# A two-layer decoder on one core: the quantised part's context chain moved beside the causal attention, its weights beside the small feed-forward

## The chip, the cores and the metric

The kernel runs on one NeuronCore of one Trainium2 chip. Its engines are PE (TensorE, matmuls, with the weight loads shown apart as PEld), DVE (VectorE), ACT (ScalarE), POOL (GpSimd) and SP (SyncE, here it only issues DMAs). They run side by side and wait for each other by semaphores. The metric is the device time of one execution in microseconds. The kernel before takes 1736.43 us (median of three runs, 1734.52 to 1740.67).

## The reference

`x` has 128 sequences of 64 tokens with 128 features, `ctx_768` 128 sequences of 64 tokens with 96 features. Six sublayers are added to `x`, each on its layer norm (the ones that matter here in code, the others in words):

```python
x = x + L0_attn(layernorm(x))            # attention, 16 heads, relative bias after the softmax, own norm
x = x + L0_xattn(layernorm(x), ctx)      # attention to the context
x = x + L0_ffn(layernorm(x))             # the small feed-forward: 64 units of 16
x = x + L1_attn(layernorm(x))            # causal attention, 16 heads of 8, alibi slopes
x = x + L1_xattn(layernorm(x), ctx)      # the quantised part, below
x = x + L1_ffn(layernorm(x))             # mixture of experts, 2 of 16 and 2 shared

def bitnet_linear(x, W, b):
    w_scale = max(mean(abs(W)), 1e-5)
    qW = sign(W) * (abs(W) > 0.5 * w_scale)             # ternary weights
    i_scale = max(max(abs(x)), 1e-8) / 127              # one number for the whole tensor
    qx = clip(round(x / i_scale), -128, 127)
    return einsum('...i,oi->...o', qx, qW) * (w_scale * i_scale) + b

vis = bitnet_linear(ctx, W_d2v, b_d2v)                  # the context chain
image_embeds = bitnet_linear(vis, W_img, b_img)
fused = bitnet_linear(text, W_txt, b_txt)               # text = layernorm(x)
for Wa, ba in ((W_att0, b_att0), (W_att1, b_att1)):
    kv = bitnet_linear(image_embeds, Wa, ba)
    k = concat(kv, kv)
    fused = fused + 0.1 * softmax(fused @ k.T / sqrt(128)) @ k
avg_img = mean(image_embeds over the sequence)
h = relu(bitnet_linear(concat(fused, avg_img), W_f1, b_f1))
return bitnet_linear(h, W_f2, b_f2)
```

The context chain (`vis`, `image_embeds`, the average, and the quantised `image_embeds`) depends on the context and the weights alone, not on `x`. Each `bitnet_linear` in it needs a maximum over the whole input before its first element can be quantised.

## The kernel before, in words

All of `x` stays in SBUF (`sb_x`), in 64 tiles of 128 tokens. `sb_G1` holds the transposed context, `sb_G3` and `sb_G2` hold what each stage needs. PSUM is eight banks. The stages run one after the other, each in one or more `nc.Block`s with a barrier behind each; `next_phase` frees the semaphores. In the quantised part even small steps are blocks of their own.

**Attention** (`attention`, lines 98 to 475; it serves all three attentions). A loop over steps `s` from -6 to 69 is unrolled for every engine. In each step PE runs `score` of tile s (L184, in the causal layer also L188 for mask and slopes), `turn_p` of tile s-1 (L198, the transposed probabilities), `mix` of tile s-2 (L214), `turn_y` and `project_out` of tiles s-3 and s-4 (L233, L237), and one operation of a coming quad of four tiles in bank 6 (`FB`): `turn` (L148) when s is 2 modulo 4, then `keys` (L158), `queries` (L153) and `values` (L167) in the next three steps. ACT copies bank 6 out at the beginning of its next step (L278, L298, L286, L315), takes the exponent (L321), and copies y (L326). DVE takes the maximum and subtracts (L366, L369), then adds to x and scales (L391, L377, L379) and takes statistics (L395). POOL normalises the tokens of the next quad (L442, four instructions), which waits for the turn of the quad before it, and adds the output bias (L451). SP spreads the keys with 16 small DMAs in a quad.

**Small feed-forward** (`shrink_ffn`). Quads of 512 tokens go through a pipeline of 25 steps. ACT's eight rectified banks (L655) and PE's products (L610, L619) alternate; DVE copies and splits; POOL normalises (L718) and adds the bias (L725), up to a quad ahead.

**Quantised part** (`bitnet`). `weights_to_ternary` (L738) sums, reduces over the partitions on POOL (L777), and makes seven ternary weights. Then, in blocks of their own: the maximum of the context (L1039), `input_scale` (L780: maximum, all-reduce on POOL L798, scales), `quantise` (L801: ACT rounds 1024 columns by adding a large constant, L810, DVE subtracts it again, L825), `bit_linear` (L829: product L838, scale and bias on ACT L847, maximum on DVE L856), and the same for `img`; the average (L1055); another `quantise`. Only then does the text start (`turn_x`, L1084).

## Time and profile before

| what | value |
|---|---|
| median of three runs | 1736.43 us |
| the profiled execution, its own time | 1734.26 us |
| its span | 1732.5 us |
| PE busy | 1402.6 us (81%) |
| DVE busy | 1290.7 us (74%) |
| ACT busy | 790.2 us (46%) |
| POOL busy | 364.4 us (21%) |

The profile cuts the span into 40 slices; the slices from about 1086 to 1240 us show PE at 0 to 5 tenths and its clock at 5, which is the beginning of the quantised part:

```profile
PE   4999996089999959978999999034577467899998
DVE  4899998848888857764777777678699788465654
PEclk9999998599999979999999999555699579799999
```

Each digit is a tenth of busy time in 43 us, or for PEclk a tenth of the full clock. Read down a column: where PE's digit is 9, PE sets the pace; where all digits are small or middling, the engines wait for each other.

### The profile page before, as it was taken

How to read it: one execution, taken by the hardware profiler on the slowest of the kernel's cores; microseconds unless marked ns; L12 is line 12 of the kernel's file. 1: busy time of each engine (PE TensorE's matmuls, PEld its weight loads, DVE VectorE, ACT ScalarE, POOL GpSimd, SP SyncE). 2: the span in 40 equal slices, each digit the busy share in tenths (PEclk: the TensorE clock that was granted, in tenths of full speed). 3: DMA queues.
4: the chain of work that ended last, by engine and by line, in shares of the span. 5: the costliest groups of instructions: out<-in, count | busy, mean ns of one | idle time of the engine just before them, and what ended most of it. 6: DMA issues, size and time to landing. Idle time of an engine off the chain costs nothing. (4 is left out here: it accounts for less than half of the span.)

```text
span 1732.5 us, 45661 instructions
## 1 busy us (share of the span) xinstructions
PE 1402.6 (81%) x18544; PEld 915.6 (53%) x18544; DVE 1290.7 (74%) x2613; ACT 790.2 (46%) x1191; POOL 364.4 (21%) x397
## 2 busy tenths in 40 slices
PE   4999996089999959978999999034577467899998
PEld 2677774057777733335777777002255124466665
DVE  4899998848888857764777777678699788465654
ACT  1554554345555528743444443264644247333331
POOL 2122210532222048503222220000210000322200
PEclk9999998599999979999999999555699579799999
DMA  5000001100010000000000000000000000224243
GB/s 225 20 19 20 20 19 50 31 12 18 19 21 18 17 1 1 1 1 11 18 17 18 17 18 8 0 0 0 1 3 2 1 0 2 51 61 115 72 116 87
DMA packets 25270, 48.97 MB, mean 28 GB/s; under 512 B 7280, under 2 KB 8304, under 8 KB 24432
## 3 DMA queue, kind: packets, MB, share of 16 engines
q1 hardware_dynamic: 25072, 46.14, 10.7%
q8 instruction: 148, 2.42, 0.6%
q14 instruction: 50, 0.41, 0.1%
HBM read 29.59 MB, written 4.72 MB: 20 GB/s over the span
## 5 line engine op out<-in xcount | busy, mean ns | idle before, releaser
L366 DVE TENSOR_REDUCE sb_ring<-banks 128x16 f32<-128x1024 f32 x192 | 234.8, 1223 | 96.9 <-PE banks L188 52.3
L321 ACT ACTIVATE sb_ring<-banks 128x1024 f32<-128x1024 f32 x192 | 196.8, 1025 | 206.1 <-PE banks L198 206.1
L442 POOL TENSOR_SCALAR sb_ring<-sb_x,sb_mean,sb_rstd 128x128 f32<-128x128 f32 x180 | 142.8, 806 | 490.1 <-PE banks L148 490.1
L369 DVE TENSOR_TENSOR sb_ring<-banks,sb_ring 128x1024 f32<-128x1024 f32 x192 | 235.1, 1225 | 6.6
L214 PE MATMUL banks<-sb_ring 128*64 128x18 f32 x6144 | 213.1, 212 | 3.4 <-DVE sb_ring L379 3.3
L214 PEld LDWEIGHTS banks<-sb_ring 128*64 128x64 f32 x6144 | 195.0, 138 | 32.9 <-issue 32.1
L198 PE MATMUL banks<-sb_pack_first,sb_ring 128*128 128x128 f32 x1536 | 206.4, 277 | 1.4 <-DVE sb_ring L369 1.4
L198 PEld LDWEIGHTS banks<-sb_pack_first,sb_ring 128*128 128x128 f32 x1536 | 167.5, 140 | 51.1 <-issue 48.5
L184 PE MATMUL banks<-sb_G,sb_ring 32*64 32x256 f32 x3072 | 132.0, 399 | 12.3 <-DVE sb_ring L369 12.0
L655 ACT ACTIVATE sb_G<-banks,sb_pack_rest 128x512 f32<-128x512 f32 x128 | 88.8, 780 | 44.3 <-PE banks L610 42.8
L141 PE MATMUL banks<-sb_pack_first 128*128 128x512 bf16 x156 | 43.7, 434 | 78.4 <-PEq L72 78.4
L1399 ACT ACTIVATE sb_ring<-banks 128x512 f32<-128x512 f32 x80 | 47.8, 597 | 130.0 <-PE banks L1348 130.0
L1463 DVE TENSOR_TENSOR sb_G<-banks,sb_ring 128x512 f32<-128x512 f32 x80 | 55.3, 691 | 60.3 <-PE banks L1349 35.6
L184 PEld LDWEIGHTS banks<-sb_G,sb_ring 32*64 32x64 f32 x3072 | 44.9, 129 | 92.5 <-DVE sb_ring L369 47.4
L1348 PE MATMUL banks<-sb_G,sb_pack_rest 128*128 128x512 f32 x160 | 87.5, 630 | 0.1
L1498 POOL TENSOR_SCALAR sb_ring<-sb_x,sb_mean,sb_rstd 128x128 f32<-128x128 f32 x56 | 45.4, 823 | 186.1 <-PE banks L1325 109.1
L1349 PE MATMUL banks<-sb_G,sb_pack_rest 128*128 128x512 f32 x160 | 84.3, 609 | 0.0
L315 ACT ACTIVATE sb_ring<-banks 64x512 f32<-64x512 f32 x96 | 61.0, 635 | 41.5 <-PE banks L167 40.7
L718 POOL TENSOR_SCALAR sb_ring<-sb_x,sb_mean,sb_rstd 128x128 f32<-128x128 f32 x64 | 61.4, 971 | 71.6 <-SPq L586 59.0
L1356 PE MATMUL banks<-sb_pack_rest,sb_G 128*128 128x128 f32 x640 | 74.2, 274 | 2.6 <-DVE sb_G L1456 2.6
L1356 PEld LDWEIGHTS banks<-sb_pack_rest,sb_G 128*128 128x128 f32 x640 | 73.0, 192 | 4.7 <-DVE sb_G L1456 2.8
L391 DVE TENSOR_TENSOR sb_x<-banks,sb_x 128x128 f32<-128x128 f32 x128 | 37.3, 292 | 48.2 <-ACT sb_ring L326 36.0
(228 smaller groups left out, 2534.4 us busy)
## 6 DMA issues: line engine op xcount, KB each, us to landing
sb_G<-scratch_comb SPq DMA_DIRECT2D x64, 256.0 KB, 6.8
sb_G<-sb_ring SPq DMA_DIRECT2D x720, 16.0 KB
sb_x<-in_x SPq DMA_DIRECT2D x8, 512.0 KB, 8.1
out_x<-sb_x SPq DMA_DIRECT2D x8, 512.0 KB, 8.0
sb_G<-in_ctxT SPq DMA_DIRECT2D x4, 768.0 KB, 9.4
sb_G<-in_pack_early SPq DMA_DIRECT2D x1, 2688.0 KB, 15.5
sb_pack_rest<-in_pack_rest SPq DMA_DIRECT2D x1, 2399.5 KB, 20.7
scratch_comb<-sb_ring SPq DMA_DIRECT2D x8, 64.0 KB
```

Source lines behind the costliest of these rows:

```text
L184: mm = pe.matmul(ps[r][64 * b:64 * b + 64, 0:256], lhsT=qT[h, g % 2, n:n + 64], rhs=km[h, g % 2, :, n:n + 64], start=True, stop=not causal)
L198: mm = pe.transpose(ps[4 + c // 4][:, P * (c % 4):P * (c % 4) + P], sx[:, t % 2, P * c:P * c + P], sb["ident"][:])
L214: mm = pe.matmul(OB[h, 2 * VW * c:2 * VW * c + 2 * VW], lhsT=pt[:, t % 2, P * c + 64 * b:P * c + 64 * b + 64], rhs=vb[:, g % 2, j, b, c, : ...
L321: act.activation(pt[:, t % 2, :].rearrange("p (g n) -> p g n", g=2), sb["banks"][:, 4:6, :], ACT.Exp).then_inc(s_exp, 1)
L366: dve.tensor_reduce(out=nmx[:, t % 2, :].rearrange("p (g h) -> p g h", g=4), in_=scores, axis=AX.X, op=ALU.max).then_inc(s_max, 1)
L369: dve.tensor_tensor(heads(sx[:, t % 2, :]), scores, nmx[:, t % 2, :].rearrange("p (g h) -> p g h", g=4) .unsqueeze(3).to_broadcast([P, 4, ...
L442: ins = pool.tensor_scalar(xn[:, j, :], x[:, t, :], sb["mean"][:, t:t + 1], sb["rstd"][:, t:t + 1], ALU.subtract, ALU.mult)
L655: act.activation(hid[:, g % 2, c, :], EB[c % 4][:, :], ACT.Relu, bias=sb["b_1"][:, c:c + 1], scale=sb["w_1"][:, c:c + 1]).then_inc(s_hid, 1)
L718: ins = pool.tensor_scalar(xn[:, g % 2, j, :], x[:, t, :], sb["mean"][:, t:t + 1], sb["rstd"][:, t:t + 1], ALU.subtract, ALU.mult)
L1348: pe.matmul(ps[a][:, :], lhsT=sb["w_gate"][:, c, :], rhs=hT[:, tokens(g)], start=True, stop=True).then_inc(s_gate, 1)
L1349: pe.matmul(ps[a + 1][:, :], lhsT=sb["w_up"][:, c, :], rhs=hT[:, tokens(g)], start=True, stop=True).then_inc(s_up, 1)
L1356: mm = pe.matmul(DB[g % 2][:, P * j:P * j + P], lhsT=hid[:, g % 2, c, P * j:P * j + P], rhs=sb["w_down"][:, c, :], start=(c == 0), stop=(c ...
```

## The change

The ten blocks of the context chain and the block of the weights leave the quantised part. Their work is put into two earlier stages:

- The **small feed-forward** gets, on DVE at the end of a step (`beside`): the sums of the weights (steps 1 to 7), the maximum of one 512-column chunk of the context in each of the steps 3 to 18, the scales (step 10), one ternary weight a step (11 to 17), the maximum of the maxima (20) and the context's scale (23). POOL gets an all-reduce behind its quad 9 and one at its end.
- The **causal attention** gets the chain in three passes n = 0, 1, 2 of 16 chunks, 21 steps apart (`CHAIN`). In step s ACT rounds chunk i at the end of its step (`round_ctx`), POOL subtracts the constant (`quantise_ctx`), in step s+1 PE multiplies between `score` and `turn_p` into bank 6 (`ctx_product`, which first waits until bank 6 has been copied out) and ACT moves the result back to `sb_G1` (`move_ctx`), in step s+2 DVE takes the maximum. Pass 2 quantises for the attention to the image and averages on DVE, without a product. Between the passes stands an all-reduce on POOL and the scales on DVE. The quantising of the context, which DVE did before, is POOL's now. PE's operation on the coming quad waits until ACT has moved the product out of bank 6.

On POOL in the causal attention, the rows below stand in its queue, from the block's entry. L451 and L543 are the output bias, L442 and L534 the normalising of a quad. Before:

```order
L451 TENSOR_TENSOR sb_x<-sb_x,sb_pack_rest 128x512
L442 TENSOR_SCALAR sb_ring<-sb_x,sb_mean,sb_rstd 128x128 x4
L451 TENSOR_TENSOR sb_x<-sb_x,sb_pack_rest 128x512
L442 TENSOR_SCALAR sb_ring<-sb_x,sb_mean,sb_rstd 128x128 x4
L451 TENSOR_TENSOR sb_x<-sb_x,sb_pack_rest 128x512
```

Now, from the last chunks of pass 0 to the first ones of pass 1 (L555 is `quantise_ctx`; an ISA row with tensors is the all-reduce, one without stands where POOL goes from one kind of work to the other):

```order
L555 TENSOR_SCALAR sb_G<-sb_G 96x512 x4
L534 TENSOR_SCALAR sb_ring<-sb_x,sb_mean,sb_rstd 128x128 x4
L543 TENSOR_TENSOR sb_x<-sb_x,sb_pack_rest 128x512
L555 TENSOR_SCALAR sb_G<-sb_G 96x512 x2
L534 TENSOR_SCALAR sb_ring<-sb_x,sb_mean,sb_rstd 128x128 x4
L543 TENSOR_TENSOR sb_x<-sb_x,sb_pack_rest 128x512
L559 ISA
L559 ISA sb_amaxall<-sb_amax 128x1
L555 ISA
L555 TENSOR_SCALAR sb_G<-sb_G 128x512
L534 TENSOR_SCALAR sb_ring<-sb_x,sb_mean,sb_rstd 128x128 x4
L543 TENSOR_TENSOR sb_x<-sb_x,sb_pack_rest 128x512
```

Between two quads' normalising there are now four chunks, and the first of the four, the one that ACT rounds in the step of PE's `turn`, stands behind the normalising and the bias that this turn releases.

On PE in the causal attention, the steps of tiles 3 and 4, before:

```order
L184 MATMUL banks<-sb_G,sb_ring 64x256 x8
L188 MATMUL banks<-sb_alibi,sb_row_of 128x256 x4
L198 MATMUL banks<-sb_pack_first,sb_ring 128x128 x8
L214 MATMUL banks<-sb_ring 64x18 x16
L233 MATMUL banks<-sb_pack_first,sb_ring 128x128
L158 MATMUL banks<-sb_ring,sb_pack_rest 128x512
```

and now:

```order
L202 MATMUL banks<-sb_G,sb_ring 64x256 x8
L206 MATMUL banks<-sb_alibi,sb_row_of 128x256 x4
L219 MATMUL banks<-sb_G,sb_t_d2v 128x512
L228 MATMUL banks<-sb_pack_first,sb_ring 128x128 x8
L244 MATMUL banks<-sb_ring 64x18 x16
L263 MATMUL banks<-sb_pack_first,sb_ring 128x128
L176 MATMUL banks<-sb_ring,sb_pack_rest 128x512
```

The product (L219) is new between the scores and the transpose of the probabilities; nothing else changed its place.

The diff, cut to its core:

```diff
@@ attention @@
+    ctx, qimg = sb["G1"], sb["G2"][:].bitcast(BF16)[:, 0:TOK]
+    rnd = sb["G3"][:, 4096:5120].rearrange("p (r n) -> p r n", r=2)
+    qc = sb["G3"][:, 5120:5632].bitcast(BF16).rearrange("p (r n) -> p r n", r=2)
-    FIRST, LAST = -6, 6
+    FIRST, LAST, CHAIN = -6, 6, NG + 5
+    def chunk(s, lag):
+        for n in range(3):
+            i = s - lag - CHAIN * n
+            if causal and 0 <= i < NG:
+                return n, i
+        return None, None
+    def scaled(s):
+        return s // CHAIN if causal and s >= 0 and s % CHAIN == NG + 2 and s // CHAIN < 2 else None
@@ PE @@
+            def front_free(s):
+                for lead, moved in ((6, s_ht), (5, s_k), (4, s_q), (3, s_v)):
+                    g = quad(s - 1, lead)
+                    if g is not None:
+                        pe.wait_ge(moved, g + 1)
+            def ctx_product(n, i):
+                rows = CTX if n == 0 else P
+                pe.wait_ge(s_cq, NG * n + i + 1)
+                pe.matmul(FB[:, :], lhsT=sb["t_d2v" if n == 0 else "t_img"][0:rows, 0:P], rhs=qc[0:rows, i % 2, :],
+                          start=True, stop=True).then_inc(s_cp, 1)
             def program(s):
-                for lag, do in ((0, score), (1, turn_p)):
-                    t = tile(s, lag)
-                    if t is not None:
-                        do(t)
+                t = tile(s, 0)
+                if t is not None:
+                    score(t)
+                n, i = chunk(s, 1)
+                if n in (0, 1):
+                    front_free(s)
+                    ctx_product(n, i)
+                t = tile(s, 1)
+                if t is not None:
+                    turn_p(t)
...
+                if n in (0, 1):
+                    pe.wait_ge(s_ce, NG * n + i + 1)
                 for lead, do in ((6, turn), (5, keys), (4, queries), (3, values)):
@@ ACT: move_ctx after the front copy, round_ctx at the end of the step @@
+            def round_ctx(n, i):
+                rows = CTX if n == 0 else P
+                after(act, s_cs, 3 * n)
+                after(act, s_cq, NG * n + i - 1)
+                if n:
+                    act.wait_ge(s_ce, NG * n)
+                act.activation(rnd[0:rows, i % 2, :], ctx[0:rows, tokens(i)], ACT.Identity, bias=sb["roundc"][0:rows, 0:1],
+                               scale=sb["inv"][0:rows, 0:1]).then_inc(s_cr, 1)
+            def move_ctx(n, i):
+                w = WS["d2v" if n == 0 else "img"]
+                act.wait_ge(s_cp, NG * n + i + 1)
+                act.activation(ctx[:, tokens(i)], FB[:, :], ACT.Identity, bias=sb["bb_d2v" if n == 0 else "bb_img"][:, 0:1],
+                               scale=sb["osc"][:, w:w + 1]).then_inc(s_ce, 1)
@@ DVE: at the end of the step @@
+                n, i = chunk(s, 2)
+                if n in (0, 1):
+                    ctx_max(n, i)
+                elif n == 2:
+                    ctx_average(i)
+                n = scaled(s)
+                if n is not None:
+                    dve.wait_ge(s_cm, (NG + 1) * n + NG)
+                    dve.tensor_reduce(out=sb["amax"][:], in_=sb["stat"][:], axis=AX.X, op=ALU.max).then_inc(s_cm, 1)
+                n = scaled(s - 2)
+                if n is not None:
+                    ctx_scale(n)
@@ POOL @@
+            def quantise_ctx(s):
+                n, i = chunk(s, 0)
+                if n is not None:
+                    rows = CTX if n == 0 else P
+                    out = qimg[:, tokens(i)] if n == 2 else qc[0:rows, i % 2, :]
+                    pool.wait_ge(s_cr, NG * n + i + 1)
+                    if n < 2:
+                        after(pool, s_cp, NG * n + i - 1)
+                    pool.tensor_scalar(out, rnd[0:rows, i % 2, :], ROUND, 127.0, ALU.subtract, ALU.min).then_inc(s_cq, 1)
+                n = scaled(s)
+                if n is not None:
+                    pool.wait_ge(s_cm, (NG + 1) * (n + 1))
+                    pool.partition_all_reduce(sb["amaxall"][:], sb["amax"][:], P, bass.bass_isa.ReduceOp.max).then_inc(s_call, 1)
             for g in range(NG):
                 if g:
                     normalise(g)
                 if not plain:
                     add_bias(g)
+                for s in range(4 * g - 10, 4 * g - 6):
+                    quantise_ctx(s)
+            for s in range(4 * NG - 10, NT):
+                quantise_ctx(s)
@@ shrink_ffn, DVE, at the end of each step @@
+            def beside(s):
...
+                if 1 <= s <= len(names):
+                    weight_sum(names[s - 1])
+                if 3 <= s < 3 + NG:
+                    ctx_max(s - 3)
+                if s == 10:
+                    weight_scales()
+                if 11 <= s < 11 + len(names):
+                    ternary(s - 11, names[s - 11])
+                if s == 4 + NG:
+                    dve.wait_ge(s_cmax, NG)
+                    dve.tensor_reduce(out=sb["amax"][:], in_=sb["stat"][:], axis=AX.X, op=ALU.max).then_inc(s_cmax, 1)
+                if s == 7 + NG:
+                    ctx_scale()
@@ shrink_ffn, POOL @@
             for g in range(NG):
                 normalise(g)
                 add_bias(g)
+                if g == 9:
+                    pool.wait_ge(s_sum, len(WS))
+                    pool.partition_all_reduce(sb["wall"][:], sb["wsum"][:], P, bass.bass_isa.ReduceOp.add).then_inc(s_all, 1)
+            pool.wait_ge(s_cmax, NG + 1)
+            pool.partition_all_reduce(sb["amaxall"][:], sb["amax"][:], P, bass.bass_isa.ReduceOp.max).then_inc(s_call, 1)
@@ bitnet @@
-    weights_to_ternary(nc, sb, sem)
     with nc.Block() as block:
         @block.vector
         def _(dve):
-            dve.tensor_reduce(out=sb["stat"][0:CTX, 0:1], in_=ctxT[0:CTX, :], axis=AX.X, op=ALU.max,
-                              apply_absolute_value=True)
-    input_scale(nc, sb, sem, "ctx", "d2v")
-    quantise(nc, sb, sem, "ctx", ctxT, qa, CTX)
-    bit_linear(nc, sb, ps, sem, "vis", "d2v", "bb_d2v", qa, sb["G3"], CTX)
-    input_scale(nc, sb, sem, "vis", "img")
-    quantise(nc, sb, sem, "vis", sb["G3"], qb)
-    bit_linear(nc, sb, ps, sem, "img", "img", "bb_img", qb, sb["G1"])
-    input_scale(nc, sb, sem, "img", "att0")
...
-    quantise(nc, sb, sem, "img", sb["G1"], qa)
+            dve.memset(sb["stat"][:], 0.0)
     turn_x(nc, sb, ps, sem, "text")
```

## Rows read from the trace of the kernel before

**Rows 1.** Windows, causal attention and removed stretch: busy us by engine, clock, DMA share, GB/s.

```profile
802.00:1071.00 269.00, 265.81 (x4459) 200.16 (x4458) 209.37 (x362) 128.57 (x195) 57.23 (x65) 1.00 0.08 17
1089.50:1183.24 93.74, 17.78 (x32) 3.35 (x32) 67.93 (x109) 49.14 (x56) 1.57 (x4) 0.50 0.00 0
```

**Rows 2.** Timeline, DVE, removed stretch: start us, length us, instruction, idle before and releaser.

```profile
1089.50 0.06 DVE L745 MEMSET sb_wsum<- 128x7 f32 x1 [0.34 <-PEq L72]
...
1104.03 8.68 DVE L1039 TENSOR_REDUCE sb_stat<-sb_G 96x1 f32<-96x8192 f32 x1 [0.54 <-PEq L742]
...
1183.24 2.14 DVE L552 TENSOR_SCALAR sb_ring<-sb_x,sb_mean,sb_rstd 128x128 f32<-128x128 f32 x8 [0.33 <-PEq L805]
```

**Rows 3.** Timeline, all engines, one quad of the causal attention.

```profile
899.78 1.04 PE L198 MATMUL banks<-sb_pack_first,sb_ring 128*128 128x128 f32 x8
...
902.38 0.28 ACT L326 ACTIVATE sb_ring<-banks 128x128 f32<-128x128 f32 x1 [0.50 <-PE banks L237]
...
904.20 1.04 PE L198 MATMUL banks<-sb_pack_first,sb_ring 128*128 128x128 f32 x8
...
906.80 0.28 ACT L326 ACTIVATE sb_ring<-banks 128x128 f32<-128x128 f32 x1 [0.50 <-PE banks L237]
...
908.62 1.04 PE L198 MATMUL banks<-sb_pack_first,sb_ring 128*128 128x128 f32 x8
...
911.23 0.28 ACT L326 ACTIVATE sb_ring<-banks 128x128 f32<-128x128 f32 x1 [0.50 <-PE banks L237]
...
912.32 1.28 ACT L315 ACTIVATE sb_ring<-banks 64x512 f32<-64x512 f32 x2 [0.81 <-PE banks L167]
...
913.27 1.04 PE L198 MATMUL banks<-sb_pack_first,sb_ring 128*128 128x128 f32 x8
...
915.67 0.60 PE L148 MATMUL banks<-sb_pack_first,sb_ring 128*128 128x128 f32 x4
...
916.38 3.13 POOL L442 TENSOR_SCALAR sb_ring<-sb_x,sb_mean,sb_rstd 128x128 f32<-128x128 f32 x4 [13.00 <-PE banks L148]
...
917.27 1.04 PE L198 MATMUL banks<-sb_pack_first,sb_ring 128*128 128x128 f32 x8
...
919.60 1.27 POOL L451 TENSOR_TENSOR sb_x<-sb_x,sb_pack_rest 128x512 f32<-128x512 f32 x1
```

**Rows 4.** Timeline, DVE, two steps of the small feed-forward.

```profile
688.03 0.75 DVE L693 TENSOR_SCALAR sb_ring<-banks,sb_pack_rest 128x512 f32<-128x512 f32 x1 [1.53 <-PE banks L628]
...
695.69 0.75 DVE L693 TENSOR_SCALAR sb_ring<-banks,sb_pack_rest 128x512 f32<-128x512 f32 x1 [1.53 <-PE banks L628]
```

**Rows 5.** Timeline, all engines, around POOL's all-reduces and its return to additions.

```profile
1211.29 0.15 DVE L788 TENSOR_SCALAR sb_isc<-sb_amaxall 128x1 f32<-128x1 f32 x1 [0.48 <-POOL sb_amaxall L798]
...
1236.32 6.44 PE L945 MATMUL banks<-sb_pack_first 128*128 128x512 bf16 x20 [4.25 <-PEq L1548]
...
1243.36 3.18 POOL L1025 TENSOR_TENSOR sb_x<-sb_x,sb_pack_rest 128x512 f32<-128x512 f32 x3 [32.10 <-issue]
...
1358.37 0.15 DVE L788 TENSOR_SCALAR sb_isc<-sb_amaxall 128x1 f32<-128x1 f32 x1 [6.24 <-POOL sb_amaxall L798]
```

**Rows 6.** Timeline, PE, two bf16 products of 512 columns.

```profile
1432.55 0.38 PE L1213 MATMUL banks<-sb_G,sb_t_f 128*128 128x512 bf16 x1
1432.77 0.38 PE L1214 MATMUL banks<-sb_qavg,sb_t_f 128*128 128x512 bf16 x1
```

**Rows 7.** Groups by form, ACT: count, busy us, mean ns, idle before.

```profile
L1156 ACT ACTIVATE sb_ring<-sb_G,sb_roundc,sb_inv 128x512 f32<-128x512 f32 x16 | 12.7, 810 | 44.1 <-PEq L1548 22.2 <-DVE sb_G L1163 21.9
```

**Rows 8.** Groups by form, POOL.

```profile
L442 POOL TENSOR_SCALAR sb_ring<-sb_x,sb_mean,sb_rstd 128x128 f32<-128x128 f32 x180 | 142.8, 806 | 490.1 <-PE banks L148 490.1
...
L1025 POOL TENSOR_TENSOR sb_x<-sb_x,sb_pack_rest 128x512 f32<-128x512 f32 x16 | 17.6, 1134 | 32.1 <-issue 32.1
```

**Rows 9.** Timeline, PE, the start of the causal attention.

```profile
792.99 1.92 PE L158 MATMUL banks<-sb_ring,sb_pack_rest 128*128 128x512 f32 x2 [0.69 <-ACT sb_ring L278]
```

**Rows 10.** Window, the same place.

```profile
794.00:797.00 3.00, 3.00 (x9) 0.90 (x8) 0.00 (x0) 0.69 (x1) 2.92 (x4) 0.57 0.00 1
```

More of the change, by code:

```diff
@@ L337, in program @@
                         do(g)
+                n, i = chunk(s, 1)
+                if n in (0, 1):
+                    move_ctx(n, i)
                 t = tile(s, 1)
@@ new lines, in ternary @@
+            def ternary(i, n):
+                k = CTX if n == "d2v" else P
+                w, width = slice(WS[n], WS[n] + 1), sb["b_" + n].shape[1]
+                dve.wait_ge(s_thr, 1)
+                dve.tensor_scalar(sb["wtmp"][0:k, 0:width], sb["b_" + n][0:k, :], sb["wnthr"][0:k, w], None,
+                                  ALU.is_lt).then_inc(s_lt, 1)
+                dve.wait_ge(s_lt, 2 * i + 1)
+                dve.scalar_tensor_tensor(out=sb["t_" + n][0:k, 0:width], in0=sb["b_" + n][0:k, :],
+                                         scalar=sb["wthr"][0:k, w], in1=sb["wtmp"][0:k, 0:width],
+                                         op0=ALU.is_gt, op1=ALU.subtract).then_inc(s_lt, 1)
@@ L707, in program @@
                         do(g)
+                beside(s)
+            names = list(WS)
             dve.tensor_copy(sb["f_sel"], sb["sel_e"][:]).then_inc(s_sel, 1)
@@ L1038, in _ @@
         def _(dve):
[L1039 to L1059 removed]
+            dve.memset(sb["stat"][:], 0.0)
     turn_x(nc, sb, ps, sem, "text")
@@ L1649, in decoder_kernel @@
         part("rnd", 2, 1024)
-        part("wtmp", 1024)
         at[0] = 0
```

110 lines of the change are left out of this document (59 added, 51 removed).

## The prediction

> **What bounds the kernel now.** I read the windows by stage first, then the DVE timeline of the stretch that the change removes, then one quad (four tiles) of the causal attention in the timeline of all engines, and last the POOL groups. The reader is to see four things.
>
> The removed stretch is a chain of short blocks in which nothing overlaps well: 93.74 us long, PE busy 17.78, POOL 1.57, the clock at 0.50 [rows 1]. It starts with the first memset of the weights block at 1089.50, passes through one DVE maximum over the whole context of 8.68 us, and ends where turn_x begins at 1183.24 [rows 2]. The causal attention, where most of it goes, is the opposite: PE is busy 265.81 of 269.00 us at clock 1.00, and DVE 209.37 [rows 1]. There PE sets the pace, and whatever holds PE lengthens the program by as much. A tile's step is the distance from one transpose of p (L198) to the next: 4.42, 4.42, 4.65 and 4.00 us in a quad of keys, queries, values and turn [rows 3]. POOL has much idle time in a quad, but not everywhere: right after PE's turn (L148, starts 915.67) it normalises the next quad from 916.38 and adds the bias until 919.60 + 1.27 = 920.87, so it is taken for 5.20 us after the start of a turn [rows 3].
>
> **The change, part by part.**
>
> *Removed:* 1183.24 - 1089.50 = 93.7 us [rows 2]. A small block with one memset stays in its place; a block of that kind costs some 0.3 us of entry and 0.1 of work, so +0.4.
>
> *Weights and the context's maximum beside the small feed-forward.* DVE gets 7 sums, 16 maxima of 96x512, and 7 pairs for the ternary weights. In its steady step (695.69 - 688.03 = 7.66 us) DVE sits idle 1.53 us before L693 [rows 4]; all it gets stands behind its last copy of the step, ahead of that wait. A maximum costs 8.68 / 16 = 0.54 us by the removed row [rows 2], so the usual step's addition fits, and the two steps with the wide f1 and f2 weights overrun it by a microsecond or so. [...] I take +1 for the stage, bounds 0 and +4. [...]
>
> [...] In the order there is an ISA row with no tensors wherever POOL goes from ordinary work to an all-reduce, and another on the way back. The trace shows the time of both: an all-reduce that follows other all-reduces keeps DVE 0.48 us, one that follows ordinary additions keeps it 6.24 [rows 5], so going there costs 5.8; going back, PE enters the block at 1236.32 and POOL's first addition starts at 1243.36, 7.0 us [rows 5]. In the kernel before, the text block's all-reduce came after others. [...] At the start of the causal attention the way back is run behind POOL's two memsets; it ends with the wait for the output bias it would have had anyway: +0.2.
>
> *Products in the causal attention.* 32 bf16 matmuls of 512 columns on PE's queue. At full clock two such follow each other at 1432.77 - 1432.55 = 0.22 us [rows 6]: +7.0. Each adds a move on ACT that is done while PE transposes p. DVE's maxima and averages, 48 of them at about 0.6 us, fit DVE's spare (269.00 - 209.37) / 64 = 0.9 us a tile [rows 1]: nothing.
>
> *The wait for POOL's quantising.* This is the term that decides. A product stands on PE between score and the transpose of p of the next step, so PE wants it at the L198 starts. It needs ACT's rounding, which stands at the end of ACT's step behind the copy of y (L326, 0.28 us), 0.81 us long by the same form elsewhere [rows 7], and then POOL's tensor_scalar over 512 columns. No row shows that one; call it q. The nearest rows are the tensor_tensor of the same width, 1.13 us back to back and 1.27 us alone [rows 3, 8], and the same operation on 128 columns with its scalars read from memory, 0.81 us [rows 8], of which four quarters would be 3.1. I take q = 1.27, because it is the same count of elements through the same engine; the ends 0.8 and 3.1 are kept.
>
> Ordinary steps: the copy ends at 902.66, 907.08 and 911.51 [rows 3]; with 0.81, q and 0.1 for handing over, the product could go at 904.84, 909.26 and 913.69, and PE wants it at 904.20, 908.62 and 913.27. That is 0.64, 0.64 and 0.42 us late. Of the 32 chunks 23 are of this kind (8, 8 and 7): 8 x 0.64 + 8 x 0.64 + 7 x 0.42 = +13.2.
>
> Steps after a turn: POOL's queue has normalise and bias of the next quad *ahead* of the chunk that was rounded in that step. Ready at 915.67 + 5.20 + q + 0.1 = 922.24, wanted at 917.27: 4.97 us late. Such chunks are 4 in each of the two products: 8 x 4.97 = +39.8.
>
> [...]
>
> *The clock.* Nine gaps of some 5 us of an idle PE are new to a stage that ran at 1.00. [...] I take 9 x 1.2 = +10.8, bounds 0 and +18.
>
> *Sum:* -93.7 + 0.4 + 1 + 5.8 + 0.2 + 7.0 + 13.2 + 39.8 + 4.7 + 10.8 = -10.8 us. The profiled execution took 1734.3 (span 1732.5), 2.1 under the median of three, 1736.4. So 1723.5 beside the profile, and 1725.6 as a median: I say 1725.
>
> **A rule weighed.** The rows of POOL show 0.81 us for 128 columns and 1.13 for 512 [rows 8], which do not settle whether q follows the width. [...]
>
> **Rivals.**
> 1. *Quantising is short, q = 0.8.* Then the late steps are 0.17, 0.17 and, for the values step, 0.4 (the front bank's copy L315 ends at 913.60 against 913.27, whatever q is [rows 3]): 5.5 in all; after a turn 4.5 x 8 = 36; restart 4.2. With 6 for the clock: -93.7 + 0.4 + 1 + 5.8 + 0.2 + 7.0 + 5.5 + 36 + 4.2 + 6 = -27.6, some 1708. For it: 0.81 us is the cost with two memory scalars, which the new one lacks. Against: nothing in the trace has 512 columns that fast.
> 2. *Quantising goes by the width, q = 3.1: slower.* Every chunk then waits: 23 x 2.4 = 55, 8 x 6.8 = 54, restart 6.5, clock 15: -93.7 + 14.4 + 55 + 54 + 6.5 + 15 = +51, some 1787. It decides from q = 1.27 + 10.8 / 32 = 1.6 on, since each microsecond of q costs 32 (all chunks). With q = 2.0 it is +13, 1749. For it: four L442 take 3.13 us for the very same number of columns. Against: the tensor_tensor at 1.13.
> 3. *The waits don't matter, all of it is hidden.* That needs POOL to reach the chunk ahead of its normalise, which the order of its queue excludes; only the 7.0, 5.8, 0.4, 0.2 and 1 remain: -79.3, 1657.
> 4. *No change:* q between 1.45 and 1.75, or a clock term at its upper end with q at 1.27.
>
> **How the numbers follow.** Forecast (q from 1.0 to 1.45) 0.37; rival 1 0.17; rival 3 0.04; rival 4 0.12; rival 2 (from q = 1.75 on) 0.30. Under 0.3% (5.2 us) a measurement of this kernel tells nothing from no change. Faster by more: 0.37 + 0.17 + 0.04 less a little for the clock = 0.57; within: 0.13; slower: 0.30. For the likeliest alone the range is 1712 to 1738; for 8 times in 10 it takes in rival 1 with a low clock term (1700) and q to 2.5 (+28 and a clock of 15: 1768).
>
> **What would show it.** In the causal attention: PE idle of about 5 us before the ctx product, released by POOL, eight times at a spacing of a quad, and once more after the all-reduce; the POOL tensor_scalar with 96x512 at about 1.27 us; 0.4 to 0.7 us of idle before the other products; the stage longer by some 75 us; clock in it under 1.00. In the text block: DVE waits about 6 us for the all-reduce. In the feed-forward: no step longer than before, save for a microsecond. The prediction is wrong if q lies over 1.6, if PE's waits after the turns are not there, or if the feed-forward grows by over 4 us.

## The result, and the profile after

The changed kernel takes 1763.56 us (median of 4 runs, 1762.31 to 1765.71) against 1736.43 (1734.52 to 1740.67) for the kernel before: ratio 1.0154, 95% interval 1.0132 to 1.0176. It is slower by 1.5%. The forecast was 1725 and faster; 1763.56 lies inside the range given (1700 to 1768), but on the other side of no change. The profiled executions have spans of 1760.5 and 1732.5 us, a difference of 28.0, and the whole of it can be placed by stage.

The page of the kernel after, parts 1 and 2 (busy time by engine; tenths of 40 slices; the row PEclk is the granted clock):

```profile
PE 1421.2 (81%) x18489; PEld 938.8 (53%) x18544; DVE 1271.6 (72%) x2619; ACT 796.3 (45%) x1215; POOL 454.2 (26%) x445
...
PE   4999995289999959977778778995377368799998
...
PEclk9999997599999979986888788996699579899999
```

Before, the last self-attention stood as slices of nine for PE (after one of eight) and for PEclk. Now slices 18 to 25 have sevens and eights in both rows, and one six in the clock's: PE is idle there, and its clock is lower too. The last two slices of the stage, 26 and 27, are back at nine; there the chain has no product any more. The turns of two quads in its third pass (timeline, PE) show the same:

```profile
1101.78 0.60 PE L166 MATMUL banks<-sb_pack_first,sb_ring 128*128 128x128 f32 x4
...
1119.27 0.60 PE L166 MATMUL banks<-sb_pack_first,sb_ring 128*128 128x128 f32 x4
```

A quad takes 17.49 us there, as in the kernel before (917.27 - 899.78 [rows 3]), though ScalarE rounds, GpSimd quantises and VectorE averages beside it. What costs time needs the product that waits on PE. POOL's busy time rose from 364.4 to 454.2, by the quantising.

The window that [rows 1] shows for the causal attention, in the kernel after (PE, PEld, DVE, ACT, POOL busy; clock; DMA share; GB/s):

```profile
802.00:1071.00 269.00, 200.71 (x2593) 141.76 (x2607) 136.50 (x239) 118.08 (x174) 98.28 (x77) 0.81 0.05 10
```

PE was busy 265.81 of these 269 us at a clock of 1.00, and is now busy 200.71 at 0.81. The first and the last row of the stage, from GpSimd's first memset in it to the statistics behind it, of the kernel before and then of the kernel after:

```profile
776.38 2.02 POOL L453 MEMSET sb_ring<- 128x2304 f32 x1 [50.15 <-POOLq L72]
...
1086.67 0.27 DVE L75 TENSOR_TENSOR sb_mean<-sb_st 128x64 f32<-128x64 f32 x1 [0.96 <-PEq L1548]
```

```profile
778.27 2.02 POOL L545 MEMSET sb_ring<- 128x2304 f32 x1 [11.49 <-POOLq L72]
...
1203.05 0.27 DVE L75 TENSOR_TENSOR sb_mean<-sb_st 128x64 f32<-128x64 f32 x1 [1.01 <-PEq L1660]
...
1206.26 1.88 DVE L662 TENSOR_SCALAR sb_ring<-sb_x,sb_mean,sb_rstd 128x128 f32<-128x128 f32 x7 [0.31 <-PEq L1168]
```

The stage took 310.3 us and takes 424.8: **+114.5**, where my sum had +75.7. What followed it up to turn_x took 1183.24 - 1086.67 = 96.6 [rows 2] and takes 1206.26 - 1203.05 = 3.2: **-93.4**, as forecast. The feed-forward grew by 0.8, the text block by 5.7; stages that the change doesn't touch differ by +1.1 and -0.7. Sum: 114.5 - 93.4 + 0.8 + 5.7 + 1.1 - 0.7 = 28.0.

What the stage waits for, and GpSimd's new instruction (waits of PE: total, times, longest; then groups of POOL by form: busy, mean ns, idle before):

```profile
PE banks L228 <- POOL sb_G L555: 37.6, 13, 6.0
PE banks L219 <- POOL sb_G L555: 30.0, 11, 5.6
```

```profile
L555 POOL TENSOR_SCALAR sb_G<-sb_G 128x512 bf16<-128x512 f32 x32 | 61.5, 1921 | 80.2 <-ACT sb_G L400 72.2 <-issue 7.0
L534 POOL TENSOR_SCALAR sb_ring<-sb_x,sb_mean,sb_rstd 128x128 f32<-128x128 f32 x60 | 46.9, 793 | 63.9 <-PE banks L166 63.9
```

L219 is the product. Where its record is missing the wait stands before L228, the transpose behind it; both lines are the wait of the product, 67.6 us in 24 places. L555 is the quantising that my prediction called q: 1.92 us, not 1.27. One step after a turn, from the timeline of all engines:

```profile
819.43 1.12 PE L166 MATMUL banks<-sb_pack_first,sb_ring 128*128 128x128 f32 x4
...
820.65 3.12 POOL L534 TENSOR_SCALAR sb_ring<-sb_x,sb_mean,sb_rstd 128x128 f32<-128x128 f32 x4 [4.02 <-PE banks L166]
...
823.86 1.27 POOL L543 TENSOR_TENSOR sb_x<-sb_x,sb_pack_rest 128x512 f32<-128x512 f32 x1
...
825.21 1.92 POOL L555 TENSOR_SCALAR sb_G<-sb_G 96x512 bf16<-96x512 f32 x1
...
827.28 0.59 PE L219 MATMUL banks<-sb_G,sb_t_d2v 96*128 96x512 bf16 x1 [4.68 <-POOL sb_G L555]
827.66 1.92 PE L228 MATMUL banks<-sb_pack_first,sb_ring 128*128 128x128 f32 x8
...
829.50 1.90 PE L244 MATMUL banks<-sb_ring 128*64 128x18 f32 x32
...
831.60 1.92 PE L176 MATMUL banks<-sb_ring,sb_pack_rest 128*128 128x512 f32 x2
...
835.66 1.04 PE L228 MATMUL banks<-sb_pack_first,sb_ring 128*128 128x128 f32 x8
```

The turn releases GpSimd's normalising, the bias follows, and only then the chunk; PE waits 4.68 us. Behind the gap the same transposes take 1.92 us that take 1.04 at 835.66, and the granted clock over all of PE's work from 827.28 to 835.60 is 0.51. (It had already dropped here behind the stage's first wait for GpSimd, of 2.41 us: the clock is 0.50 from 820.48 to 822.60. Ahead of the next such gap, which ends at 857.26, the clock is 1.00 from 840 to 851, and it is 0.50 from 857.26 to 866.20.) The clock is a second cost of the same wait, and a larger one than I gave it.

### The profile page after: what moved, and what is told of

Same layout as the page of the kernel before. It is cut to its first block and busy times, and to the rows that moved or that the text cites. A ratio compares the mean times of both kernels' runs of the same rounds, so it can differ in the third digit from the quotient of the medians.

```text
span 1760.5 us, 45393 instructions
## 1 busy us (share of the span) xinstructions
PE 1421.2 (81%) x18489; PEld 938.8 (53%) x18544; DVE 1271.6 (72%) x2619; ACT 796.3 (45%) x1215; POOL 454.2 (26%) x445
## 5 line engine op out<-in xcount | busy, mean ns | idle before, releaser
L228 PE MATMUL banks<-sb_pack_first,sb_ring 128*128 128x128 f32 x1536 | 215.0, 285 | 39.3 <-POOL sb_G L555 37.6
L534 POOL TENSOR_SCALAR sb_ring<-sb_x,sb_mean,sb_rstd 128x128 f32<-128x128 f32 x180 | 142.3, 802 | 385.7 <-PE banks L166 385.7
L244 PE MATMUL banks<-sb_ring 128*64 128x18 f32 x6144 | 221.4, 216 | 3.4 <-DVE sb_ring L438 3.3
L244 PEld LDWEIGHTS banks<-sb_ring 128*64 128x64 f32 x6144 | 203.0, 143 | 34.4 <-issue 33.5
L228 PEld LDWEIGHTS banks<-sb_pack_first,sb_ring 128*128 128x128 f32 x1536 | 176.3, 145 | 53.8 <-issue 49.3
L202 PE MATMUL banks<-sb_G,sb_ring 32*64 32x256 f32 x3072 | 136.9, 413 | 12.7 <-DVE sb_ring L428 12.4
L555 POOL TENSOR_SCALAR sb_G<-sb_G 128x512 bf16<-128x512 f32 (+1 forms) x48 | 92.1, 1920 | 142.8 <-ACT sb_G L400 134.4
L159 PE MATMUL banks<-sb_pack_first 128*128 128x512 bf16 x156 | 47.3, 463 | 77.7 <-PEq L72 77.7
```

The source lines that it names most:

```text
L202: mm = pe.matmul(ps[r][64 * b:64 * b + 64, 0:256], lhsT=qT[h, g % 2, n:n + 64], rhs=km[h, g % 2, :, n:n + 64], start=True, stop=not causal)
L228: mm = pe.transpose(ps[4 + c // 4][:, P * (c % 4):P * (c % 4) + P], sx[:, t % 2, P * c:P * c + P], sb["ident"][:])
L244: mm = pe.matmul(OB[h, 2 * VW * c:2 * VW * c + 2 * VW], lhsT=pt[:, t % 2, P * c + 64 * b:P * c + 64 * b + 64], rhs=vb[:, g % 2, j, b, c, : ...
L534: ins = pool.tensor_scalar(xn[:, j, :], x[:, t, :], sb["mean"][:, t:t + 1], sb["rstd"][:, t:t + 1], ALU.subtract, ALU.mult)
L555: pool.tensor_scalar(out, rnd[0:rows, i % 2, :], ROUND, 127.0, ALU.subtract, ALU.min).then_inc(s_cq, 1)
```

## The experiments

Theory A: the stage grew by PE's waits for GpSimd's quantising (its length, and its place behind the normalising), and by the clock that falls in these waits. Its rivals: the clock has another cause (B), the product's wait is the bank's or ScalarE's (C), VectorE's added work lengthens the steps (D). The stage lengths below are taken between the same two instructions as above. The ratios are to the kernel before, run beside each experiment.

### Filling the gaps: the clock by itself

The fill also stands ahead of the first product of the second pass (`s == 22`). The matmuls' arguments are not shown in full.

```diff
                     front_free(s)
+                    if s % 4 == 3 or s == 22:
+                        for _ in range(20):
+                            pe.matmul(FB..., lhsT=full[:, 0:P], rhs=full..., start=True, stop=True)
                     ctx_product(n, i)
```

> Edit on the changed kernel: ahead of the product that follows a turn (8 of them, and of the first product of the second chunk pass) TensorE does 20 matmuls of nothing (0.22 us each, 4.4 us together) into the bank that the product overwrites, inside the gap of about 4.7 us that it now waits for GpSimd. Theory A (the growth of the last self-attention is the waits for GpSimd's quantising, and a clock that falls because TensorE stands idle in them): the waits are filled, not shortened, the granted clock of the stage comes back to near 1.00, and the roughly 29 us that my sum leaves to the clock shrink to under 8: about 1740 us, 1732 to 1750. Theory B (the clock or the slower matmuls have another cause than these gaps): no gain, 1760 to 1770.

Measured: 1740.23 us, ratio 1.0026 (1.0013 to 1.0039). The stage takes 398.1 us, 26.7 less than in the changed kernel, though GpSimd does the same in the same order; 1.8 of this lies at the stage's start, ahead of the edit, so 24.9 is the fill's. One gap and the matmuls behind it (timeline, PE), and then the window of 50 us around it:

```profile
849.19 4.49 PE L219 MATMUL banks<-sb_pack_first 128*128 128x512 bf16 x20
854.74 0.39 PE L225 MATMUL banks<-sb_G,sb_t_d2v 96*128 96x512 bf16 x1 [1.06 <-POOL sb_G L562]
854.96 1.04 PE L234 MATMUL banks<-sb_pack_first,sb_ring 128*128 128x128 f32 x8
855.93 1.11 PE L250 MATMUL banks<-sb_ring 128*64 128x18 f32 x32
```

```profile
850.00:900.00 50.00, 41.76 (x562) 27.16 (x559) 27.95 (x50) 24.79 (x37) 22.22 (x16) 1.00 0.06 12
```

Here L219 is the fill, L225 the product and L234 the transpose. PE still comes to its product 5.6 us late, but with useless work in most of the gap the transpose behind it takes 1.04 and the clock is 1.00. Over the window from 802 to 1071 us the clock is 0.99, against 0.81 with the gaps empty. That work which does nothing makes the kernel 23 us faster shows that the idle of PE takes the clock away; B falls. The distance from one product after a turn to the next is 857.26 - 827.28 = 29.98 us in the changed kernel and 854.74 - 827.27 = 27.47 here: each such gap costs 2.5 us of clock, not the 1.2 of my sum.

### The place in GpSimd's queue

The all-reduce between the passes keeps its place behind the bias (the lines for that are not shown).

```diff
             for g in range(NG):
+                quantise_ctx(4 * g - 10)
                 if g:
                     normalise(g)
                 if not plain:
                     add_bias(g)
-                for s in range(4 * g - 10, 4 * g - 6):
+                for s in range(4 * g - 9, 4 * g - 6):
                     quantise_ctx(s)
```

> Edit on the changed kernel: where the next quad is due, GpSimd quantises the waiting chunk ahead of the quad's normalising (3.12 us) and bias addition (1.27 us), not behind them. Theory A: the 8 waits of 5.6 us fall to the ordinary one of about 1.3 us (the quad's normalising has slack), 8 x 4.3 = 34 us off and 15 to 25 us of clock with them: about 1708 us, 1700 to 1718. Theory C (the waits after a turn come from elsewhere in the step: the bank that the quad's products hold, ScalarE's rounding): the waits stay near 5 us behind the turn and the time stays within 10 us of 1763.

Measured: 1721.51 us, ratio 0.9925 (0.9898 to 0.9952); the stage takes 380.0 us, 44.8 less. C falls: only GpSimd's order changed, and the long waits are gone. The size is 13 us short of what I expected, though, and outside the range, and the waits of PE and two places of its timeline say why:

```profile
PE banks L219 <- POOL sb_G L555: 38.9, 28, 4.7
```

```profile
871.25 0.38 PE L219 MATMUL banks<-sb_G,sb_t_d2v 96*128 96x512 bf16 x1 [1.56 <-POOL sb_G L555]
871.47 1.04 PE L228 MATMUL banks<-sb_pack_first,sb_ring 128*128 128x128 f32 x8
872.44 1.11 PE L244 MATMUL banks<-sb_ring 128*64 128x18 f32 x32
...
877.85 0.38 PE L219 MATMUL banks<-sb_G,sb_t_d2v 96*128 96x512 bf16 x1 [1.79 <-POOL sb_G L555]
878.06 1.05 PE L228 MATMUL banks<-sb_pack_first,sb_ring 128*128 128x128 f32 x8
879.04 1.90 PE L244 MATMUL banks<-sb_ring 128*64 128x18 f32 x32
```

The 28 waits that are left have a mean of 1.4 us; the one of 4.7 is the restart. I had expected the clock to come back with gaps so short. It did so in part: 0.92 over the window from 802 to 1071 us, with slow spells behind a gap of 1.79 and none behind one of 1.56 just ahead of it. Why the one and not the other isn't settled.

### The product a step later

The averages of the third pass keep their step (the lines for that are not shown).

```diff
# PE's product and ScalarE's move of the chunk:
-                n, i = chunk(s, 1)
+                n, i = chunk(s, 2)
# VectorE's maximum of it:
-                n, i = chunk(s, 2)
+                n, i = chunk(s, 3)
```

> Edit on the changed kernel: each chunk's product, its move and its maximum come one step (about 3.9 us) later, so that GpSimd has a step more for each chunk; nothing else moves. Theory A: ordinary waits (up to 1.3 us) vanish, the eight of 5.6 us fall to about 1.7 us, and most of the clock's part comes back: 1763.6 - 28 - 31 - 25 = about 1680 us, 1672 to 1695. Theory C (the product's wait is the bank's, or the step is lengthened by the product itself): within 10 us of 1763.

Measured: 1673.19 us, ratio 0.9625 (0.9604 to 0.9646), stage 338.7 us, 86.1 less than in the changed kernel. PE's waits for the quantising are 8.6 us, and the clock over 802 to 1071 is 0.98:

```profile
PE banks L219 <- POOL sb_G L556: 8.6, 9, 1.8
```

Nothing was made shorter: the same instructions on the same engines, with three numbers changed. This is theory A's strongest witness against C. Of C a rest stays: PE waits 2.2 us in eight places for ScalarE's copy out of the bank.

### The quantising on VectorE

```diff
+                n, i = chunk(s, 0)                       # at the end of VectorE's step
+                if n in (0, 1):
+                    dve.wait_ge(s_cr, NG * n + i + 1)
+                    dve.tensor_scalar(qc[...], rnd[...], ROUND, 127.0, ALU.subtract, ALU.min).then_inc(s_cq, 1)
-                if n is not None:                        # on GpSimd
+                if n == 2:
```

> Edit on the changed kernel: the 32 chunks of the first two passes are quantised by VectorE at the end of its step (0.42 us each) and not by GpSimd (1.92 us); the third pass stays on GpSimd. Theory A: no wait for GpSimd is left but the restart's all-reduce, the clock is back, and the last self-attention costs its old 310 us plus 7 us of products plus the restart: 1763.6 - 45 - 28 - 25 = about 1665 us, 1655 to 1685; VectorE's own extra 0.42 us a step hides, since it is not the bound of a step. Theory D (VectorE's extra work, the maxima and the averages beside its own, lengthens the steps): what is left is more than 1690.

Measured: 1679.82 us, ratio 0.9679 (0.9658 to 0.9699), stage 335.0 us. It is in the range, 15 us above the value that I had worked out, and well under the 1690 of theory D. The waits for the quantising are 7.8 us in 21 pieces, none over 0.7. These waits, and the instruction that takes GpSimd 1.92 us, on VectorE (timeline):

```profile
PE banks L219 <- DVE sb_G L507: 7.8, 21, 0.7
...
853.32 0.41 DVE L507 TENSOR_SCALAR sb_G<-sb_G 96x512 bf16<-96x512 f32 x1
```

### The length by itself

Half of the quantising in the first two passes is left out; the other 256 columns of a chunk are set to zero once, ahead of the loop (not shown).

```diff
-                    pool.tensor_scalar(out, rnd[0:rows, i % 2, :], ROUND, 127.0, ...)
+                    w = 256 if n < 2 else 512
+                    pool.tensor_scalar(out[:, 0:w], rnd[0:rows, i % 2, 0:w], ROUND, 127.0, ...)
```

> Edit on the changed kernel: in the first two passes GpSimd quantises only the first 256 of a chunk's 512 columns (the other 256 are set to zero once, so half of the quantising is left out), at the same places of its queue. By the two widths read (0.80 us at 128, 1.92 us at 512) the instruction should take about 1.17 us, a little under the 1.27 us that my sum assumed. The prediction's sum at that duration, if nothing else in it is wrong: 1725 - 32 x 0.1 = about 1722 us. Theory A, which adds that the clock falls more than I allowed because the 8 long gaps remain (about 4.9 us each): 1763.6 - 32 x 0.75 - a few us of clock = 1728 to 1742 us, so still at about the time of before. If 1722 or less comes out, the duration of the instruction was my only error; if 1728 or more, the clock was a second one.

Measured: 1741.32 us, ratio 1.0024 (1.0010 to 1.0037); the stage takes 403.5 us. The group of POOL (busy, mean ns) and the window:

```profile
L558 POOL TENSOR_SCALAR sb_G<-sb_G 128x256 bf16<-128x256 f32 x16 | 17.1, 1069 | 63.6 <-ACT sb_G L400 56.1 <-issue 7.1
```

```profile
802.00:1071.00 269.00, 217.87 (x2923) 156.03 (x2938) 153.64 (x268) 129.82 (x191) 77.35 (x82) 0.81 0.06 11
```

This is the run that splits my error. With q at 1.07 us, under the 1.27 that I assumed, the kernel is no faster than before (the sum gives about 1719 for it), and the clock is 0.81 as with the full length. So q was not the only term that was wrong: had I known q, I should still have missed by the clock.

### Both errors taken away

Half width and fill together; again half of the quantising in the first two passes is left out.

> Edit on the changed kernel: both single edits at once, half-width quantising on GpSimd in the first two passes (half of the quantising left out) and the 20 fill matmuls ahead of the product after a turn. The two terms that I blame are then both taken away: the instruction is shorter than I assumed (1.07 us measured at 256 columns, 1.27 assumed) and the clock cannot fall. The prediction's sum without its clock term and at 1.07 us: 1725 - 10.8 - 32 x 0.2 = about 1708 us; the fill of 4.4 us may overfill gaps that are now about 4.8 us, so 1704 to 1722. If 1725 or more comes out, a third term of the sum is wrong too.

Measured: 1718.18 us, ratio 0.9900 (0.9882 to 0.9917), stage 379.2 us. It lies in the range expected, but 10 us over the value I worked out. At half width the fill gives back 403.5 - 379.2 = 24.3 us of the stage, much as it did at full width. Of the 10 us, two are the stage's slow start, which my sum had at 0.2. Of the rest I can name one part, the clock early in the stage, where already the first fill is slow, 6.21 us against 4.49 for the second (timeline; then the window, PE's part of it; then a later product behind its fill):

```profile
820.56 6.21 PE L219 MATMUL banks<-sb_pack_first 128*128 128x512 bf16 x20
...
802.00:850.00 48.00, 43.61 (x507) 0.89 0.06 12
...
850.84 0.39 PE L225 MATMUL banks<-sb_G,sb_t_d2v 96*128 96x512 bf16 x1 [0.20 <-POOL sb_G L565]
```

A clock of 0.89 over 48 us is some 5 us of work at full speed. The rest, some 3 us, is open. The fill at full speed isn't too long for its gap: behind it PE still waits 0.20 us for the quantising at 850.84.

### The feed-forward half alone

The context chain is taken out of the attention (not shown) and put back into blocks after it; the ternary weights, the context's maximum and its scale stay beside the feed-forward.

```diff
     with nc.Block() as block:
         @block.vector
         def _(dve):
             dve.memset(sb["stat"][:], 0.0)
+    quantise(nc, sb, sem, "ctx", sb["G1"], qa, CTX)
+    bit_linear(nc, sb, ps, sem, "vis", "d2v", "bb_d2v", qa, sb["G3"], CTX)
...
+    quantise(nc, sb, sem, "img", sb["G1"], qa)
     turn_x(nc, sb, ps, sem, "text")
```

> Edit on the changed kernel: only the feed-forward half of the change stays (weights to ternary, context maximum and scale beside the small feed-forward); the context chain runs in blocks after the last self-attention, as in the kernel before. The rival, that the feed-forward half costs the feed-forward more than it removes (its VectorE work delays the feed-forward, or its all-reduces hold GpSimd up): 1735 or more.

Measured: 1721.37 us, ratio 0.9909 (0.9886 to 0.9933). This half is worth 15.6 us. The expectation of 1717 left out the start of the attention: the stage takes 312.3 us here, 2.0 more than before, though no chunk is in it. Of its 5.8 us the runs show the time alone, not that code is loaded in it: VectorE waits 6.08 us for the chain's first all-reduce, at 1121.83, and 0.49 for the next, at 1146.31. So the chain half, as written, costs 1763.6 - 1721.4 = 42 us, and it is in that half alone that the loss lies.

### Both cures, and an all-reduce issued early

The later product and the quantising ahead of the normalising together:

> Edit on the changed kernel: both edits at once, product, move and maximum of a chunk one step later, and the chunk due at a turn quantised ahead of the normalising. Theory A: of the later product's run 8.6 us of waits for GpSimd were left (nine of about 1 us), most of them right after a turn or at the restart; they fall to 2 to 4 us: 1673.2 - 6 = about 1667 us, 1662 to 1672. Rival: the normalising now comes 1.9 us later and the turn of the next quad waits for it instead: 1673 or more.

Measured: 1663.41 us, ratio 0.9591 (0.9556 to 0.9626), stage 325.1 us. PE waits once for a quantising, 1.1 us at the restart, and the clock over the usual window is 1.00:

```profile
802.00:1071.00 269.00, 261.35 (x4249) 193.59 (x4264) 223.03 (x394) 176.93 (x266) 148.25 (x114) 1.00 0.08 17
```

The stage is still 14.8 us longer than before. The products are 7.0 of it, the start some 2, PE's waits for ScalarE's copy out of the bank 2.4; the rest is open.

In the changed kernel 57.6 us pass from the beginning of the text's turning to the copy of the scales (1263.87 - 1206.26), and 51.9 before (1235.13 - 1183.24), 5.7 more. The next run asks whether they go away when GpSimd has done an all-reduce after its ordinary work ahead of the text block. To the kernel with both cures one instruction was added at the end of GpSimd's queue in the stage, an all-reduce whose result nobody uses:

```diff
+            if causal:
+                pool.wait_ge(s_cs, 6)
+                pool.partition_all_reduce(sb["amaxall"][:], sb["amax"][:], P, ...)
```

> [...] If so: 5 to 6 us less than the kernel with both edits, about 1661 us. If the 5.7 us have another cause: the same time as that kernel, within 1.5 us.

Measured: 1658.01 us, ratio 0.9542 (0.9516 to 0.9567), 5.4 less. The text block's all-reduce as VectorE sees it (timeline, DVE), in the kernel with both cures and then with the early all-reduce:

```profile
1139.79 0.15 DVE L929 TENSOR_SCALAR sb_isc<-sb_amaxall 128x1 f32<-128x1 f32 x1 [6.43 <-POOL sb_amaxall L939]
```

```profile
1135.05 0.15 DVE L932 TENSOR_SCALAR sb_isc<-sb_amaxall 128x1 f32<-128x1 f32 x1 [0.49 <-POOL sb_amaxall L942]
```

The wait went from 6.43 to 0.49 us. GpSimd's idle time now stands ahead of the added all-reduce, whose result nobody waits for: 5.87 us before 1076.88 (timeline, POOL). So the 5.7 us belong to an all-reduce that follows ordinary work; what GpSimd does in them no run shows.

### VectorE's share

On the kernel with both cures, VectorE's 48 maxima and averages over 512 columns are cut to 8 and 16 columns; the rest of the reducing is left out.

```diff
-    in_=ctx[:, tokens(i)], axis=AX.X, op=ALU.max
+    in_=ctx[:, tokens(i)][:, 0:8], axis=AX.X, op=ALU.max
-    in_=ctx[:, tokens(i)].rearrange("p (b s) -> p b s", s=SEQ)
+    in_=ctx[:, tokens(i)].rearrange("p (b s) -> p b s", s=SEQ)[:, :, 0:2]
```

> Edit on the kernel with later product and quantising ahead of normalising (1663.4 us): VectorE's context maxima and averages read 8 and 16 columns of a chunk and not 512, so that nearly all of its added work (some 0.5 us a step) is left out, with the same waits. Theory A (VectorE's added work lies in its slack; TensorE bounds the step): within 3 us of 1663.4. Theory D (VectorE's added work lengthens the steps and makes up the 14.8 us by which this stage is still longer than before): 1650 to 1656.

Measured: 1663.44 us, ratio 0.9586 (0.9569 to 0.9603), the same as the 1663.41 with the full width. The 32 maxima went from 21.6 us of VectorE's time to 4.8:

```profile
L454 DVE TENSOR_REDUCE sb_stat<-sb_G 128x1 f32<-128x8 f32 x32 | 4.8, 151 | 0.0
```

VectorE's part is hidden; D falls.

### Quantising on VectorE with the later product

> Edit on the changed kernel: product, move and maximum one step later, the first two passes quantised by VectorE (0.42 us) at the end of its step, and GpSimd's all-reduce for nothing at the end of the stage. It differs from the fastest so far (1658.0 us, quantising on GpSimd ahead of normalising) by the engine that quantises. Theory A (no wait for quantising is left in either, TensorE bounds the step): within 3 us of 1658. Rival: VectorE's step grows by 0.5 us and it becomes the bound of the steps with the most work: 1661 to 1668.

Measured: 1656.02 us, ratio 0.9545 (0.9521 to 0.9568). Against the 1658.01 of the version that quantises on GpSimd this is no difference that these runs can tell (the intervals are nearly the same). Once the product comes a step later, the slow engine is as good as the fast one. Both versions beat the kernel before by 4.5% and the changed kernel by 6%.

## Why the prediction was wrong, step by step

The mechanism was the one described: eight waits after turns and one at the restart, released by GpSimd, at the spacing of a quad, 0.5 to 1.6 us before most other products (2.4 before one; eight of the 32 show no wait), and a clock under 1.00. Two terms of the sum had the wrong size, and the sign hung on them.

| term | forecast, us | what the traces give, us |
| --- | --- | --- |
| removed stretch and what stays in its place | -93.3 | -93.4 |
| beside the feed-forward | +1 | +0.8 |
| the text block's all-reduce | +5.8 | +5.7 |
| start of the attention | +0.2 | +2.5 |
| 32 products and their waits | +64.7 | +85.5 (the prediction's own working at the measured q = 1.92) |
| clock | +10.8 | +26.5 (what the stage's 114.5 leave) |
| stages not touched | 0 | +0.4 |
| sum | -10.8 | +28.0 |

Either error alone turns the sign: with q = 1.92 and my clock the sum is +10.0, with q = 1.27 and this clock +4.9 (estimates from the table).

*The length of the quantising* is the step that failed first: "I take q = 1.27, because it is the same count of elements through the same engine". It is 1.92. I chose the nearest row by the width of the tile, and of another operation. It missed by 0.65 us; the same operation on 128 columns, taken four times [rows 8], would have missed by 1.2. The rows left q open between 0.81 and 3.1, and the point from which the sum turns positive, 1.6, lay between them. Put into the prediction's own sum, with 23 ordinary products, eight after a turn and one at the restart, q = 1.92 gives 28.2 + 45.0 + 5.4 = 78.5 for the waits, 20.8 more than forecast. The fill run checks that sum without the clock's part: its stage is 87.8 us longer than before, 0.7 of it at the start, and the sum says 78.5 + 7.0 = 85.5. So the working of the waits held to within 2 us; its input did not. The trace of the changed kernel itself has 67.6 us of such waits and not 78.5, since a product behind a slow spell comes too late to wait; that saving stands in the clock's row.

Of the two ends that were kept for q, 0.8 lies 1.1 us under the 1.92 of the trace and 3.1 lies 1.2 over it. Four quarters of 0.81, 3.1 us, was too much: 0.79 us at 128 columns, 1.07 at 256 and 1.92 at 512 don't lie on one line through zero. VectorE takes 0.41 us for the 96 x 512 that take GpSimd 1.92.

*The clock* is the second. No run shows the 1.2 us a gap that the sum takes; what the runs show is 2.5. The spell behind a gap lasts from 827.3 to 835.5, some 8 us, in which the work loses about 3.7 (0.88 the transposes, 0.79 the matmuls behind them, 0.90 the pair for the keys, and 1.1 the rest); 1.1 of that comes back, since the next product is then late enough not to wait (its transpose at 835.66 has no idle before it). That makes 2.5 for each gap. The whole term is what the stage's 114.5 leave: 114.5 - 2.5 - 85.5 = 26.5. The fill run, which takes the idle away and leaves the waits, gives 24.9 back behind the start; nine gaps at 2.5 make 22.5 of it, and the rest is not placed. My upper bound, 18, was too low: I had read the price off three microseconds that I had picked myself [rows 10].

*The smaller terms.* No run shows the +1 for the feed-forward or the +4.7 for the restart as the sum has them; the stage beside the feed-forward grew by 0.8, and at the restart PE waits 5.14 us (timeline, PE, 959.91). The +5.8 is the difference of two waits, 6.24 and 0.48 [rows 5], and VectorE's wait in the text block is now 6.21 (timeline, DVE, 1240.04); no run shows what GpSimd does in that time.

*The start of the attention* is 2.3 us longer than forecast: from GpSimd's memset to PE's first scores it takes 804.43 - 778.27 = 26.16 us, and 800.06 - 776.38 = 23.68 before. PE's 16 fill matmuls at its start take 6.57 us against 5.13 before (timelines of after and of before, PE):

```profile
778.31 6.57 PE L159 MATMUL banks<-sb_pack_first 128*128 128x512 bf16 x16 [5.72 <-PEq L72]
...
804.43 0.69 PE L202 MATMUL banks<-sb_G,sb_ring 32*64 32x256 f32 x16
```

```profile
776.42 5.13 PE L141 MATMUL banks<-sb_pack_first 128*128 128x512 bf16 x16 [5.25 <-PEq L72]
...
800.06 0.69 PE L184 MATMUL banks<-sb_G,sb_ring 32*64 32x256 f32 x16
```

It is 6.34 with the feed-forward half alone, and 5.82 in the fill run, whose code is the same up to there. So it seems to come with that half and to differ from one execution to the next; how, was not tried.

*The all-reduce beside the feed-forward* is covered. GpSimd is away from its quads for 13.1 us, from 682.17 to 695.30, of which the all-reduce itself is 0.49, and is ahead of PE again by 722.10, where it waits for PE (timeline, POOL):

```profile
687.81 0.49 POOL L909 PARTITION_ALL_REDUCE sb_wall<-sb_wsum  x1 [5.64 <-issue]
695.30 3.15 POOL L895 TENSOR_SCALAR sb_ring<-sb_x,sb_mean,sb_rstd 128x128 f32<-128x128 f32 x4 [7.00 <-issue]
...
722.10 3.83 POOL L895 TENSOR_SCALAR sb_ring<-sb_x,sb_mean,sb_rstd 128x128 f32<-128x128 f32 x4 [1.38 <-PE banks L710]
```

*The rivals.* Rival 2, slower by a long quantising, is what came, though not by its rule that the length goes by the width: it priced q = 2.0 at 1749, and 1763.6 came, mostly by the clock. The break-even point of q = 1.6 was too high for the same reason. The half-width run has q = 1.07 and no gain, so as the change is written the break-even lies under 1.07 us. Rival 3, everything hidden, was ruled out for this order of the queue, and rightly; it forecast 1657 with 5.8 us for the text block's all-reduce in it. The version like that in which the waits are gone takes 1663.4; 1658.0 and 1656.0 came only with that wait taken away as well, so that the agreement with 1657 is luck.

## What to carry to other kernels

Work put onto a helper engine beside a bound one has to be ready before the bound engine reaches its consumer: put the consumer a step later if the buffers allow it. It cost three numbers here and was worth 90 us, about as much as moving the work to an engine four times as fast at it, 0.41 against 1.92 us, at the old place (84 us). Look in particular at what the helper does first in the step in which its own main work comes due.

Where a dense stage of TensorE gets new gaps, count the slow spell behind each as well as the gap (here 8 to 9 us at a clock of 0.50 to 0.51, which cost 2.5 us a gap), and read its length from a whole spell; if in doubt, fill one with work that does nothing, and the run gives the clock's part by itself.

For an operation whose length isn't in the trace, neither the same operation on another width nor another operation on the same width need be a good neighbour: here one missed by 1.2 us and the other by 0.65. Where the break-even lies between two such bounds, the sign of the forecast is open, whatever value is taken between them.

## What the runs showed of the hardware that I had not expected

- GpSimd's tensor_scalar that subtracts and takes the minimum, from f32 to bf16, takes 1.92 us for 128 x 512 (changed kernel, L555, mean of 32) and 1.07 for 128 x 256 (half width, L558, mean of 16). For 96 x 512 it takes 1.92 there and 0.41 on VectorE (quantising on VectorE, L507, mean of 16).
- In the changed kernel, TensorE's gap of 5.58 us that ends at 857.26 was followed by 8.94 us at a granted clock of 0.50. With nine gaps of 4.7 to 6.0 us in the stage, 30 us apart for the most part, the clock from 802 to 1071 us is 0.81. With matmuls of nothing ahead of the product in these gaps it is 0.99. With waits of 0.3 to 2.4 us in nearly every step and one of 4.7 (GpSimd quantising ahead of normalising) it is 0.92.
- In the changed kernel GpSimd stood idle for 5.6 to 5.9 us ahead of three all-reduces after ordinary work (L909 once, L559 twice), and for 7.0 us ahead of the ordinary work behind two of them (at 695.30 and 957.41). What it does in that time no run shows. With an all-reduce issued early, VectorE's wait for the next one fell from 6.43 to 0.49 us.
